# DLRM tower on one core: a software pipeline of two and a half slots in place of seven, with u augmented by a shift row and products turned in strides

## The chip, the cores and the metric

The kernel runs on one core of a Trainium2 chip. The metric is the device time of one execution in microseconds; before the change it was 198.19 us, the median of three runs (197.97 to 198.96). The profile is of one further execution, whose span from first to last instruction is 196.9 us.

## What is computed

512 samples, each with 26 table rows of 64 numbers and a dense vector of 256. The rows go through a layer norm of 128 channels, a mix of the 26 fields into 32, and another layer norm; with the dense vector's own normalised row they make 33 vectors of 128, whose pairwise products go into a linear layer with layer norm (384 of 512 outputs are used) and three dense layers.

```python
x = layer_norm(dense_t @ Wd.T, gd, bd)
y = layer_norm(jnp.einsum('bnd,ed->bne', sparse_t, Ws), gs, bs)
y = jnp.einsum('bne,pn->bep', y, Wsi)
y = layer_norm(y, gsi, bsi)
T = jnp.concatenate([x[:, None, :], jnp.swapaxes(y, 1, 2)], axis=1)
Z = jnp.einsum('bnd,bmd->bnm', T, T)
out = layer_norm(Z[:, TRIL_I, TRIL_J] @ Wl.T, gl, bl) * mask
h = jnp.maximum(jnp.concatenate([out, r_dense_t], axis=1) @ W_top1 + b_top1, 0.0)
h = jnp.maximum(h @ W_top2 + b_top2, 0.0)
y = h @ W_top3
```

## The kernel before, in words

The samples are cut into 8 chunks of 64, each of 13 tiles of 128 gathered rows (emb), and each chunk into 4 windows of 16 samples, so there are N = 32 windows. Eight windows (128 samples) are a block, and there are 4 blocks. GpSimd issues 104 indirect gathers, one per tile, three chunks deep (NBUF = 3); from chunk 3 on it waits until the rows of the chunk three back are scaled (L291 to L299).

Every engine runs its own loop over slots n, in order, and waits on semaphores. In slot n a window is at different stages, which are named by their lag:

- lag 0: TensorE turns the gathered rows (L752), ScalarE copies them (et, L580). One slot later they are multiplied by the Gram matrix of the centred weights (L799). VectorE makes qe (L405) and var (L412) from it, ScalarE std (L545), VectorE the reciprocal and es, the scaled rows (L499, L419). These are done in two groups a chunk, of 8 and 5 tiles.
- lag LC = 4: TensorE mixes the scaled rows into u (L818), one half of the window in partitions 0 to 63 of the bank, the other in 64 to 127. ScalarE copies both halves into u as fp32r numbers (L615).
- lag LV = 5: VectorE subtracts each fp32r copy from the bank into the other half of the partitions (L435), so that u holds the high and the low part. TensorE makes v (vp) in three fp32r passes: the shift rows (L850), then u by the high and by the low weights (L855). ScalarE squares it (vsq, L682).
- lag LV + 1 = 6: VectorE sums the squares (ss, L441), ScalarE takes the root (sd, L601), VectorE the reciprocal (L493), and writes T = v x r (L503).
- lag LG = 7: TensorE makes the products of the 33 vectors, 16 samples in one bank (L839), ScalarE copies them to zs one slot on (L557).

A block's last part starts when its eight windows are through, and is spread over eleven slots, block_at(n, 1) to block_at(n, 11): two VectorE transposes of zs into ZT (L426), a wrap copy and a repack by ScalarE (L565, L569), the turning of four tiles (L775) and of the 80 remaining features (L743) by TensorE, zf_hi, zf and zf_lo (L585, L586, L483), 12 fp32r passes and one fp32 product for the layer (L720, L897), its norm (L594, L596, L488, L676), turning (L762) and affine step (L636), and the dense layers (L724, L448, L620, L730, L608, L920, L628). h1d, the dense part of the first layer, is made in slots 1 to 4 (L863, L650); the weights are centred and split in slots 4 to 12 (L530 to L534, L667, L477). finish_x (L377 to L379) normalises the dense row in slot 1, pair_coefficients (L384 to L398) runs in slot 5, and ScalarE puts x into T at the first window of each chunk from slot 4 on (L643). SLOTS is 50. For the last block the steps are pulled closer, and keep_clock (L689) fills TensorE's waits with products that nobody reads.

## Time and profile before

| | |
|---|---|
| median of three runs | 198.19 us (197.97 to 198.96) |
| the profiled execution's span | 196.9 us |
| PE busy, instructions | 158.4 us (80%), 1936 |
| DVE busy | 140.1 us (71%), 295 |
| ACT busy | 115.5 us (59%), 318 |
| POOL busy | 101.8 us (52%), 108 |
| mean granted TensorE clock | 0.957 |

PE is TensorE, PEld its weight loads, DVE VectorE, ACT ScalarE, POOL GpSimd, SP SyncE; L503 is line 503 of the kernel. Busy time of PE is that of its records, which overlap: a busy PE is not PE at its peak. A granted clock of 1 is 2.4 GHz and 0.5 is 1.2 GHz. The profile gives one execution, so the time of a single operation is steady to some nanoseconds, while a start depends on everything ahead of it. The page's span is from the first to the last instruction; a run's time is measured around it.

### The profile page before, as it was taken

How to read it: one execution, taken by the hardware profiler on the slowest of the kernel's cores; microseconds unless marked ns; L12 is line 12 of the kernel's file. 1: busy time of each engine (PE TensorE's matmuls, PEld its weight loads, DVE VectorE, ACT ScalarE, POOL GpSimd, SP SyncE). 2: the span in 40 equal slices, each digit the busy share in tenths (PEclk: the TensorE clock that was granted, in tenths of full speed). 3: DMA queues.
4: the chain of work that ended last, by engine and by line, in shares of the span. 5: the costliest groups of instructions: out<-in, count | busy, mean ns of one | idle time of the engine just before them, and what ended most of it. 6: DMA issues, size and time to landing. Idle time of an engine off the chain costs nothing.

```text
span 196.9 us, 4815 instructions
## 1 busy us (share of the span) xinstructions
PE 158.4 (80%) x1936; PEld 117.8 (60%) x1936; DVE 140.1 (71%) x295; ACT 115.5 (59%) x318; POOL 101.8 (52%) x108
## 2 busy tenths in 40 slices
PE   0377486998785889868999599999869899889675
PEld 0233253886574656457876497787659767477363
DVE  2498637578786998999798899879889969530010
ACT  2115147768689656575757867766784775652511
POOL 2787777777777777777777777775000000000000
PEclk9999999559799999996999999999999999999999
DMA  4913511117311111111111111111000000000000
GB/s 133 298 29 85 197 27 28 30 27 226 98 25 28 27 30 27 30 27 30 25 31 24 30 27 30 27 30 30 0 3 0 3 2 3 0 3 0 0 0 0
DMA packets 6381, 8.22 MB, mean 42 GB/s; under 512 B 3380, under 2 KB 3895, under 8 KB 6232
## 3 DMA queue, kind: packets, MB, share of 16 engines
q0 software_dynamic: 3328, 3.41, 9.0%
q1 hardware_dynamic: 3032, 4.51, 7.3%
q8 instruction: 15, 0.25, 0.5%
q14 instruction: 6, 0.05, 0.1%
HBM read 7.92 MB, written 0.00 MB: 40 GB/s over the span
## 4 chain that ended last, share of the span: by engine, by line
DVE 31%; PE 24%; POOL 17%; ACT 14%; issue 9%; DMA 3%; SPq 0%; ACTq 0%
POOL emb L296 17%; DVE u L435 7%; DVE ss L441 6%; DVE T L503 6%; PE ps L724 5%; ACT u L615 4%; PE ps L720 3%; PE ps L730 3%; PE ps L818 3%; DVE es L419 2%; ACT zn L636 2%; DVE ZT L426 2%; DVE qe L405 2%; DMA emb<-in_tables,idx 2%; ACT sd L601 2%
## 5 line engine op out<-in xcount | busy, mean ns | idle before, releaser
L296 POOL DMA_INDIRECT emb<-in_tables,idx x104 | 101.6, 977 | 34.6 <-issue 31.4
L818 PE MATMUL ps<-mix,es 128*64 128x64 f32 (+5 forms) x320 | 28.0, 300 | 6.0 <-DVE es L419 5.8
L435 DVE TENSOR_TENSOR u<-ps,u 64x256 fp32r<-64x256 f32 x64 | 27.0, 421 | 3.7 <-ACT u L615 1.8
L818 PEld LDWEIGHTS ps<-mix,es 128*64 128x64 f32 x320 | 22.0, 147 | 11.4 <-DVE es L419 7.1
L615 ACT ACTIVATE u<-ps 64x256 fp32r<-64x256 f32 x64 | 23.8, 372 | 6.8 <-PE ps L818 5.5
L601 ACT ACTIVATE sd<-ss,eps 128x16 f32<-128x16 f32 x32 | 9.9, 308 | 28.9 <-DVE ss L441 28.9
L441 DVE TENSOR_REDUCE ss<-vsq 128x16 f32<-128x512 f32 x32 | 21.9, 686 | 3.6 <-ACT vsq L682 2.7
L503 DVE TENSOR_TENSOR T<-ps,r 128x512 f32<-128x512 f32 x32 | 22.1, 692 | 1.0
L682 ACT ACTIVATE vsq<-ps 128x512 f32<-128x512 f32 x32 | 19.0, 595 | 2.1 <-PE ps L855 1.5
L752 PE MATMUL ps<-const_sb,emb 128*128 128x128 f32 x56 | 12.9, 289 | 7.8 <-DMA emb<-in_tables,idx 7.8
L752 PEld LDWEIGHTS ps<-const_sb,emb 128*128 128x128 f32 x56 | 8.2, 149 | 18.3 <-DMA emb<-in_tables,idx 11.2
L799 PE MATMUL ps<-gram,et 128*128 128x128 f32 (+1 forms) x112 | 18.3, 283 | 0.0
L799 PEld LDWEIGHTS ps<-gram,et 128*128 128x128 f32 x112 | 16.4, 203 | 1.4 <-issue 0.9
L850 PE MATMUL ps<-sw,bs 128*128 128x512 f32 x32 | 17.2, 537 | 0.0
L839 PE MATMUL ps<-T 128*32 128x34 f32 x1024 | 15.3, 202 | 2.3 <-ACT zs L557 2.1
L724 PE MATMUL ps<-zn,w_sb 128*128 128x128 f32 x96 | 12.3, 280 | 4.4 <-ACT zn L636 4.4
L839 PEld LDWEIGHTS ps<-T 128*32 128x32 f32 x1024 | 11.7, 114 | 5.8 <-issue 3.7
L724 PEld LDWEIGHTS ps<-zn,w_sb 128*128 128x128 f32 x96 | 11.4, 192 | 6.3 <-ACT zn L636 6.2
L580 ACT ACTIVATE et<-ps 128x256 f32<-128x256 f32 (+1 forms) x32 | 11.5, 358 | 5.8 <-PE ps L752 5.7
L855 PE MATMUL ps<-u,wg_hi 128*128 128x512 f32 x32 | 13.4, 420 | 0.0
L855 PE MATMUL ps<-u,wg_lo 128*128 128x512 f32 x32 | 13.3, 417 | 0.0
L405 DVE TENSOR_TENSOR qe<-ps,emb 128x512 f32<-128x512 f32 (+1 forms) x16 | 9.5, 592 | 4.1 <-PE ps L799 3.6
(133 smaller groups left out, 253.1 us busy)
## 6 DMA issues: line engine op xcount, KB each, us to landing
emb<-in_tables,idx POOLq DMA_INDIRECT x104, 2.5
w_sb<-in_w SPq DMA_DIRECT2D x2, 512.0 KB, 5.4
wl_sb<-in_wlt SPq DMA_DIRECT2D x1, 1024.0 KB
w_sb<-in_w SPq DMA_DIRECT2D x1, 768.0 KB
dn<-in_dense_t SPq DMA_DIRECT2D x1, 512.0 KB, 5.1
const_sb<-in_consts SPq DMA_DIRECT2D x1, 425.0 KB, 3.0
wsi_sb<-in_wsi_rows SPq DMA_DIRECT2D x1, 208.0 KB, 3.8
wd_sb<-in_wdt SPq DMA_DIRECT2D x1, 128.0 KB, 3.9
```

Of the source, the lines that this page charges most:

```text
L296: nc.gpsimd.indirect_dma_start(emb[:, c % NBUF, t, :], None, tables, bass.IndirectOffsetOnAxis(ap=idx[:, at:at + 1], axis=0),).then_inc(ga ...
L435: nc.vector.tensor_tensor(u[to, m % 2, h, :], up[m % 2][at, 0:HP], u[at, m % 2, h, :].bitcast(F32), ALU.subtract).then_inc(u2_ok, 1)
L441: nc.vector.tensor_reduce(ss[:, m % 2, :], vsq[:, m % 2, :].rearrange("p (s q) -> p s q", s=WIN), AX.X, ALU.add).then_inc(ss_ok, 1)
L503: nc.vector.tensor_tensor(T[:, cm % 2, WIN * wm:WIN * (wm + 1), 2:C], vp[m % 2].rearrange("p (s q) -> p s q", s=WIN), r2[:, m % 2, :].unsq ...
L615: nc.scalar.activation(u[HALVES[h], m % 2, h, :], up[m % 2][HALVES[h], 0:HP], ACT.Copy).then_inc(u_copied, 1)
L682: nc.scalar.activation(vsq[:, m % 2, :], vp[m % 2], ACT.Square).then_inc(sq_ok, 1)
L724: last = nc.tensor.matmul(f_bank(k)[:, i * BLK:(i + 1) * BLK], w1_sb[:, kk, i * P:(i + 1) * P], zn[:, kk, :], start=(kk == 0), stop=(kk == 2))
L752: last = nc.tensor.transpose(etp[:, p - PAIRS[w][0], :], emb[:, c % NBUF, t0:t0 + 2, :].rearrange("p t d -> p (t d)"), ident)
L799: last = nc.tensor.matmul(qp[:, at:at + 2 - lone, :], et[:, p, :], gram[:, D * lone:], start=True, stop=True)
L818: last = nc.tensor.matmul(up[m % 2][part, PROJ * s0:PROJ * (s0 + ns)], es[:, cm % 2, t, :], mix[:, t, at:at + ns, :].rearrange("p b q -> p ...
L839: last = nc.tensor.matmul(gp[32 * j:32 * j + 32, at:at + C], T[:, cm % 2, s, 2:C], T[:, cm % 2, s, :], start=True, stop=True)
L855: last = nc.tensor.matmul(vp[m % 2], w, x, start=False, stop=(i == 1))
```

## The change

- Slots: window n is turned, copied, multiplied by the Gram matrix, and its rows scaled in slot n; mixed, copied, taken to channels and squared in slot n + 1; summed, scaled into T, multiplied and copied in slot n + 2. SLOTS is 34. The row groups are now one a window, of 4, 3, 3 and 3 tiles, and always two transposes and two Gram products a window (a group of 3 turns one tile twice).
- u: ScalarE copies both halves of the window into partitions 0 to 63 as fp32 numbers; partition 64 of u holds the mixed field sums, written once, and partition 64 of the weights (wga) the shift bs. v is one fp32 product with 65 rows. The subtractions, the shift pass and the preparation of both go away, and the banks of u and of the turned rows are one each.
- Products: rows of ZT are 35 long, so that all pairs are reached in strides; three tiles of stride 3 and one of stride 9 are turned, and the remaining features come in four products of 32 rows each (strides 1, 1, 36, 36) into one tile of 128 (zf5). The wrap and the repack go. VectorE's transposes are of 24 and 10 columns where they were 17 and 17. zf_lo is subtracted from the bank, in two halves.
- Blocks: the last part of a block takes offsets 0 to 7, starting in slot 10 for block 0; that of the last block stands behind the loop. The layer's product starts with the first two tiles.
- Weights: centring takes two operations a tile and not three, in slots 2 to 6; the split is in slots 7 to 10; finish_x is in slot 0, pair_coefficients in slot 3.
- GpSimd waits for the scaled rows by group and not by chunk.

The core of the diff: the loops over the slots in their order, and the functions whose operations change.

```diff
-                m = n - LV
-                if 0 <= m < N:
-                    dve.wait_ge(u_copied, 2 * (m + 1))
-                    for h, (at, to) in enumerate((HALVES, HALVES[::-1])):
-                        nc.vector.tensor_tensor(u[to, m % 2, h, :], up[m % 2][at, 0:HP],
-                                                u[at, m % 2, h, :].bitcast(F32), ALU.subtract).then_inc(u2_ok, 1)
...
+            for n in range(SLOTS):
+                if 0 <= n - 2 < N:
+                    squares_of_channels(n - 2)
+                k = block_at(n, 0)
+                if k is not None:
+                    turn_first(k)
+                k = block_at(n, 6)
+                if k is not None:
+                    add_dense(k)
+                if 0 <= n - 2 < N:
+                    scale_channels(n - 2)
+                k = block_at(n, 4)
+                if k is not None:
+                    scale_of_out(k)
+                if n < N:
+                    rows_by_gram(n)
+                    variance(n)
+                k = block_at(n, 0)
+                if k is not None:
+                    turn_second(k)
+                k = block_at(n, 1)
+                if k is not None:
+                    low_features(k)
+                if n < N:
+                    scale_rows(n)
+                if n == 0:
+                    finish_x()
+                if n == 3:
+                    pair_coefficients()
+                if n == 4:
+                    clear_turned()
+                if 0 <= n - WLM_SLOT < NQ:
+                    low_weights(n - WLM_SLOT)
...
+            def copy_u(m):
+                act.wait_ge(u_done, m + 1)
+                for h in range(2):
+                    nc.scalar.activation(u[0:D, m % 2, HP * h:HP * (h + 1)], up[D * h:D * h + D, 0:HP],
+                                         ACT.Copy).then_inc(u_copied, 1)
...
+            for n in range(SLOTS):
+                if 0 <= n - 2 < N:
+                    std_of_channels(n - 2)
+                if n < N:
+                    copy_turned(n)
+                if 0 <= n - 1 < N:
+                    copy_u(n - 1)
+                k = block_at(n, 1)
+                if k is not None:
+                    first_features(k)
+                    second_features(k)
+                k = block_at(n, 4)
+                if k is not None:
+                    std_of_out(k)
+                k = block_at(n, 5)
+                if k is not None:
+                    affine(k)
+                if n % NW == 1 and n < N:
+                    put_x(n // NW)
+                if n < N:
+                    std_of_rows(n)
+                k = block_at(n, 4)
+                if k is not None:
+                    scale_out(k)
+                if 0 <= n - 1 < N:
+                    square_channels(n - 1)
+                k = block_at(n, 6)
+                if k is not None:
+                    relu_first(k)
+                k = block_at(n, 7)
+                if k is not None:
+                    relu_second(k)
+                if 0 <= n - 2 < N:
+                    copy_products(n - 2)
+                k = block_at(n, 7)
+                if k is not None:
+                    copy_y(k)
...
+            def to_channels(m):
+                pe.wait_ge(u_copied, 2 * (m + 1))
...
+                nc.tensor.matmul(vp[m % 2], wga[:, :], u[:, m % 2, :], start=True, stop=True).then_inc(v_done, 1)
...
+            def turn_rest(k):
...
+                turn_tile(turn_b[k], 2)
+                turn_tile(turn_b[k], 3)
+                for j, (start, step) in enumerate(SHORT_AT):
+                    last = nc.tensor.matmul(five_bank[k][PROJ * j:PROJ * (j + 1), 2 * BLK:3 * BLK],
+                                            ZT[:, strided(start, step, PROJ)], ident, start=True, stop=True)
...
+            for n in range(SLOTS):
+                if n < N:
+                    turn_rows(n)
+                if 0 <= n - 1 < N:
+                    mix_rows(n - 1)
+                if n < N:
+                    by_gram(n)
+                k = block_at(n, 1)
+                if k is not None:
+                    turn_plain(k)
+                    turn_rest(k)
+                k = block_at(n, 2)
+                if k is not None:
+                    out_products(k, 3, 6)
...
+                k = block_at(n, 6)
+                if k is not None:
+                    first_layer(k, 2)
+                    first_layer(k, 3).then_inc(m1_done, 1)
+                k = block_at(n, 7)
+                if k is not None:
+                    second_layer(k, 0)
+                    second_layer(k, 1).then_inc(m2_done, 1)
+                if 0 <= n - 1 < N:
+                    to_channels(n - 1)
...
+                k = block_at(n, 4)
+                if k is not None:
+                    turn_out(k)
+                k = block_at(n, 5)
+                if k is not None:
+                    first_layer(k, 0)
+                    first_layer(k, 1)
+                if 0 <= n - 2 < N:
+                    products(n - 2)
+                k = block_at(n, 7)
+                if k is not None:
+                    third_layer(k)
...
+            turn_plain(LAST)
+            turn_rest(LAST)
+            out_products(LAST, 0, 12)
+            out_five(LAST)
+            keep_clock(6)
+            turn_out(LAST)
+            keep_clock(3)
...
```

The passes of the layer stand at offsets 1 to 3, three after v at offset 1, three before it and three after it at offset 2, two before it and one with the fp32 product after it at offset 3.

## Rows read from the trace of the kernel before

**Rows 1.** The page, busy time and share of the span by engine.

```profile
PE 158.4 (80%) x1936; PEld 117.8 (60%) x1936; DVE 140.1 (71%) x295; ACT 115.5 (59%) x318; POOL 101.8 (52%) x108
```

**Rows 2.** Timeline, VectorE: start and length in us, line, operation; windows 8 and 31.

```profile
75.28 0.69 DVE L503 TENSOR_TENSOR T<-ps,r 128x512 f32<-128x512 f32 x1
...
167.90 0.69 DVE L503 TENSOR_TENSOR T<-ps,r 128x512 f32<-128x512 f32 x1
```

**Rows 3.** Groups by line and shape: busy us, mean ns of one, idle before.

```profile
L435 DVE TENSOR_TENSOR u<-ps,u 64x256 fp32r<-64x256 f32 x64 | 27.0, 421 | 3.7 <-ACT u L615 1.8
...
L615 ACT ACTIVATE u<-ps 64x256 fp32r<-64x256 f32 x64 | 23.8, 372 | 6.8 <-PE ps L818 5.5 <-issue 0.5
...
L441 DVE TENSOR_REDUCE ss<-vsq 128x16 f32<-128x512 f32 x32 | 21.9, 686 | 3.6 <-ACT vsq L682 2.7
...
L682 ACT ACTIVATE vsq<-ps 128x512 f32<-128x512 f32 x32 | 19.0, 595 | 2.1 <-PE ps L855 1.5
...
L601 ACT ACTIVATE sd<-ss,eps 128x16 f32<-128x16 f32 x32 | 9.9, 308 | 28.9 <-DVE ss L441 28.9
...
L426 DVE STREAM_TRANSPOSE ZT<-zs 128x544 f32<-128x544 f32 x8 | 9.5, 1198 | 0.8 <-ACT zs L557 0.8
...
L580 ACT ACTIVATE et<-ps 128x256 f32<-128x256 f32 x24 | 9.3, 386 | 2.3 <-PE ps L752 2.2
...
L493 DVE RECIPROCAL r<-sd 128x16 f32<-128x16 f32 x32 | 7.8, 242 | 2.6 <-ACT sd L601 2.6
...
L405 DVE TENSOR_TENSOR qe<-ps,emb 128x320 f32<-128x320 f32 x8 | 3.9, 492 | 2.2 <-PE ps L799 1.9
...
L530 ACT ACTIVATE osq<-wl_sb 128x512 f32<-128x512 f32 x4 | 2.5, 615 | 0.0
```

**Rows 4.** One line's instructions: least, median and greatest ns, first and last start.

```profile
L296 POOL DMA_INDIRECT emb<-in_tables,idx x104: 940/944/2602, 3.6 to 135.7; - x104
...
L752 PE MATMUL ps<-const_sb,emb x56: 270/273/454, 14.1 to 141.8; 128*128 128x128 f32 x56
```

**Rows 5.** Timeline of the last 15 us.

```profile
182.52 1.02 PE L897 MATMUL ps<-wl,zf 80*128 80x512 f32 x2
...
183.58 0.60 ACT L594 ACTIVATE osq<-ps 128x512 f32<-128x512 f32 x1 [1.48 <-PE ps L897]
...
184.62 0.16 DVE L488 RECIPROCAL ost<-ost 128x1 f32<-128x1 f32 x1 [7.05 <-ACT ost L596]
...
186.04 1.15 ACT L636 ACTIVATE zn<-ps,vec 128x128 f32<-128x128 f32 x3 [0.64 <-PE ps L762]
...
187.25 2.94 PE L724 MATMUL ps<-zn,w_sb 128*128 128x128 f32 x24 [0.78 <-ACT zn L636]
...
190.23 0.69 DVE L448 TENSOR_TENSOR h1s<-ps,h1d 128x512 f32<-128x512 f32 x1 [5.44 <-PE ps L724]
...
190.96 0.63 ACT L620 ACTIVATE h<-h1s 128x512 f32<-128x512 f32 x1 [3.76 <-DVE h1s L448]
...
191.64 2.05 PE L730 MATMUL ps<-h,w_sb 128*128 128x128 f32 x16 [0.98 <-ACT h L620]
```

**Rows 6.** Timeline, five earlier stretches.

```profile
10.51 2.76 DVE L346 TENSOR_TENSOR mix<-wsic,const_sb 128x2496 f32<-128x2496 f32 x1
...
17.24 3.35 DVE L377 RECIPROCAL xr<-xsd 128x512 f32<-128x512 f32 x1 [0.41 <-ACT xsd L654]
...
23.22 1.88 PE L863 MATMUL ps<-dn,w_sb 128*128 128x512 f32 x4
...
86.49 0.61 PE L799 MATMUL ps<-gram,et 128*128 128x128 f32 x4
...
89.13 1.38 PE L818 MATMUL ps<-mix,es 128*64 128x96 f32 x10 [2.03 <-DVE es L419]
...
109.54 0.77 PE L818 MATMUL ps<-mix,es 128*64 128x64 f32 x10
...
110.24 0.46 PE L839 MATMUL ps<-T 128*32 128x34 f32 x32
```

More of the change, by code:

```diff
@@ L85, in pieces, with strided, pair_of, pairs @@
     return out
-def tower(nc, tables, ids, base, consts, wst, wsi_rows, gs, bs, gsi_pairs, gsi, bsi, wlt, wlx,
+def strided(start, step, count):
+    return slice(start, start + step * (count - 1) + 1, step)
+def pair_of(place):
+    c, q = divmod(place - FIRST, ROW)
+    return (c, q) if 0 <= c < PROJ and q < PROJ else None
+def pairs(w):
+    t0, t1 = GROUP[w]
+    out = [(t, t) for t in range(t0, t1 - 1, 2)]
+    return out + [(t1 - 2, t1 - 1)] * ((t1 - t0) % 2)
+def tower(nc, tables, ids, base, consts, wst, wsi_rows, gs, bs, pair_shifts, wlt,
           dense_t, wdt, gd, bd, gl, bl, w1, b1, w2, b2, w3, out):
@@ new lines, in scale_of_out, with add_dense @@
+            def scale_of_out(k):
+                dve.wait_ge(o_sd, k + 1)
+                nc.vector.reciprocal(ost[:, 2:3], ost[:, 1:2]).then_inc(o_r, 1)
+            def add_dense(k):
+                dve.wait_ge(m1_done, k + 1)
+                if k == 0:
+                    dve.wait_ge(hd_ok, 4)
+                nc.vector.tensor_tensor(h1s[:, :, :], l1_bank[k].rearrange("p (i b) -> p i b", i=4),
+                                        h1d[:, :, k * BLK:(k + 1) * BLK], ALU.add).then_inc(hs_ok, 1)
@@ new lines, in _ @@
+                if n < N:
[8 more added lines that the diff above has]
+                    low_weights(n - WLM_SLOT)
+            turn_first(LAST)
+            turn_second(LAST)
+            low_features(LAST)
+            scale_of_out(LAST)
+            add_dense(LAST)
@@ new lines, in scale_out, with affine @@
+            def scale_out(k):
+                act.wait_ge(o_r, k + 1)
+                nc.scalar.activation(on[:, :], o_bank[k][:, 0:USED], ACT.Copy, scale=ost[:, 2:3]).then_inc(on_ok, 1)
+            def affine(k):
+                if k == 0:
+                    act.wait_ge(ld_top, 16 * 6)
+                act.wait_ge(z_t, k + 1)
+                for i in range(3):
+                    nc.scalar.activation(zn[:, i, :], on_bank[k][:, i * BLK:(i + 1) * BLK], ACT.Identity,
+                                         bias=bl_c[:, i:i + 1], scale=gl_c[:, i:i + 1]).then_inc(z_c, 1)
@@ L684, in _ @@
+            first_features(LAST)
+            second_features(LAST)
+            std_of_out(LAST)
+            scale_out(LAST)
+            affine(LAST)
+            relu_first(LAST)
+            relu_second(LAST)
+            copy_y(LAST)
         @block.tensor
@@ L925, in layouts @@
+            last.then_inc(m1_done, 1)
+            keep_clock(3)
+            for i in range(2):
+                last = second_layer(LAST, i)
+            last.then_inc(m2_done, 1)
+            third_layer(LAST)
 def layouts(inputs):
```

949 lines of the change are left out of this document (414 added, 535 removed).

## The prediction, made before the changed kernel was run

> **What bounds the kernel now.** I read the page first: VectorE is busy 71% of the span and TensorE 80% [rows 1]. The writes of T, one per window, give the pace: window 8 is written at 75.28 us and window 31 at 167.90, so 92.6 us for 23 slots, 4.03 a slot [rows 2]. Next, which engine fills those 4.03 us. VectorE does two u subtractions (0.84), ss (0.69), r (0.24), T (0.69) and a quarter of a chunk's qe, var and es, which are of 512 and 320 columns (3 x (0.69 + 0.49) / 4 = 0.9), 3.4 us, and with a block's two transposes (2.4), h1s (0.69) and zf_lo, of the same width, over eight slots another 0.5: 3.9 of 4.03 [rows 2, 3, 5]. So before, VectorE's own work is the bound, and the depth of the pipeline hides every round trip: each engine finds its input ready. Close under it lies GpSimd: 104 gathers from 3.6 us to 135.7, 1.28 each or 4.17 for a window's 3.25 tiles, never held; the last transposes of gathered rows come at 141.8 [rows 4]. From T of window 31 to the end are 29 us of tail.
>
> **What goes.** The u subtractions leave VectorE: 0.84 us a slot, 27 us in all, and this is the bound. ScalarE loses the wrap and the repack. The three fp32r passes for v become one fp32 product: one such product in fp32 takes 1.02 us to its result (two records) [rows 5], two take 1.88, so 0.86 each in a row [rows 6], against three passes of 0.23 (estimated as a quarter of the fp32 one and a step) and their 0.17 to the result. TensorE's total stays. Slots fall from 50 to 34.
>
> **What comes: round trips inside a slot.** Now window n is turned, squared and scaled in slot n, mixed and taken to channels in n+1, normalised in n+2, on engines that run in order. Take the start of ss(n-2) as 0, and 0.04 us from one engine to the next (h1s starts at 190.23 for 0.69, the ReLU that waits for it at 190.96) [rows 5]. ScalarE: sd 0.73 to 1.04, copy of the turned rows to 1.46, then u(n-1), two copies of 0.37 to 0.39 with the step between them, to 2.27 [rows 3]. TensorE's v(n-1) waits for that: 2.33 to 3.35. ScalarE squares it, 3.38 to 3.98 [rows 3], and ss(n-1) starts at 4.02. The second chain: T(n-2) ends at 2.04; the gram product waits for the turned copy, 1.52 to 2.13 (0.61) [rows 6]; qe, var, std, reciprocal and es follow one another, 0.38 + 0.37 + 0.30 + 0.17 + 0.37 by interpolation between 320 and 512 columns (the two rows are 0.20 us apart) [rows 2, 3], to 3.9. A plain slot is thus 4.03 us: latency has taken the place of the 0.84 us, and the gain is gone before any block work.
>
> Every slot from 10 on has block work too, and it sits inside these chains. The transposes are 24 and 10 columns of 34, 1.68 and 0.70 us from 1.20 for 17 [rows 3]. By offset d in the block:
> - d0: the first transposes come ahead of r, the second ahead of es; T ends at 3.39, es at 5.66. Slot 5.7.
> - d1: TensorE turns four tiles and makes four short products (8 records at 0.12, from 24 records in 2.94 [rows 5]) ahead of v; ScalarE's copies, low_features and std queue behind them. 5.4.
> - d2 and d3: six passes (0.23 each), then three and the K=128 product of 0.86, around v. 4.4 and 4.2.
> - d4: std_of_out (1.04 up to the reciprocal's start [rows 5]) follows u's copies, and VectorE waits for it at 2.4 with qe, var, es behind; scale_out (0.6) then delays the squares. 6.3. TensorE waits from 3.6 to 5.7 in turn_out, with the next products queued behind.
> - d5: affine (1.16) ahead of std. 4.5.
> - d6: VectorE waits in add_dense for first_layer(k,2) and (k,3), which TensorE does only after that slot's gram product, so m1_done comes at about 4.1 where VectorE was free at 0.7; r, T, qe, var, es are all behind it. 7.7.
> - d7: second_layer (16 records, about 1.9) ahead of v; relu_second and copy_y ahead of the next sd. 5.8.
> The sum is 43.9 us a block, three blocks, where before took 8 x 4.03 = 32.2. GpSimd's 33.4 no longer limits: its wait for es(c-3) costs nothing while the pipeline is late.
>
> **The first ten slots.** finish_x stands in slot 0 behind es(0). I put its reciprocal, 3.35 us, at about 22 us (17.24 in before), since the 2.76 us of mix now come ahead of wdc and slot 0 ahead of finish_x [rows 6]; with the two operations after it xt is ready at 26.8. ScalarE's put_x waits for that in slot 1 with std(1) queued behind. Slot 2 starts at 28.5, slot 3 at 32.5. One centring of 1.5 us in slots 2 to 6 (an accumulating pass of 0.62, its read-out, a second pass of like length), the dense part's products and their copy in slots 1 to 4 (twice 0.86 and the result, 1.9, then 0.7), and pair_coefficients in slot 3 (eleven small operations, estimated from their widths at 2.7) give 42.3 for slot 4 [rows 3, 5]. Then sd of slots 5, 6 and 7 comes at 50.5, 56.8 and 61.8, with centring between one sd and the next (3.2 for the chain; 0.3 for the products' copy, 136 columns, taken like sd; 1.5; once 1.3 for sumx) [rows 3]. From slot 7 the two halves of a weight tile, 0.7 each, stand between two slots: 67.4, 73.2, and 78.6 for the start of slot 10. Not in the trace as such: bounds are 69 (before's T(8) at 75.28 less the part of slot 10 before T and some overlap) and 84 (half clock throughout). I take 78.6, nearest to the durations.
>
> **Sum.** 78.6 + 1.3 (the last weights in slot 10) + 2 x 43.9 + 30.4 (d0 to d5) + 5.2 (slot 32 has no new window, so no gram product ahead of first_layer) = 203.3 for slot 33. T(31) starts at 204.8. Tail from the slot's start: products copied 5.2, transposes to 7.8, turned tiles and short products to 9.2, twelve passes and the last product to 12.9, then as in rows 5: 183.58 to 186.04 for std, scale and turning (2.5), affine 1.2, first layer 3.0, add and relu 1.4, second layer 2.1, third, y and the issue 1.6, and 1.6 to the end. That is 26.4: 24.9 from T(31), against 29.0 in before, a gain of 4. Together 229.7 of span. The profiled span is 196.9 and the median 198.19, so 1.3 around it: 231.0. TensorE's clock: after an idle 2.03 us at 89.13 the passes took 1.38 us instead of 0.77 [rows 6], 1.2 instead of 2.4 GHz. d4 has a like pause in each block; in the slot after it the mix, gram and v cost about 1 us more on the chain. Three such pauses, 3 us. Forecast **234.0 us**. Its own range is 216 to 246: the start 9 less or 5 more, the slots 5% either way, the clock 0 to 8.
>
> Two places where the pages bear on it. The turned tiles are read in strides of 3 and 9 elements and the short ones of 36; no row here reads weights so, and I price them at the rows of contiguous ones, twice that as the upper end. The Trainium skill, "SBUF — State Buffer", section "Door 1: The DMA port swizzle", says that an access that goes to a new 16-byte line each time pays a penalty, which speaks against these strides; if each of the eight reads took twice its 0.12 us, four blocks would cost 4 us more, and the sum would be 238.
> The four short products write 32 partitions each; 32 such records of T take 0.46 us together [rows 6]. The Trainium skill, "TensorE: Matmul & The Clock Gate", section "Part 3: Packing small matmuls — row/col tiling", says that products with distinct groups of output columns run side by side, and the trace agrees in that row. By it the four cost 0.3 instead of 0.95 us, 2.6 us less in four blocks, 231.
>
> **Rivals.** (A) Half clock. TensorE's work is broken by a wait in nearly every slot, so the lower level could hold in half of them: gram 0.5 and v 0.8 more on the chain, 1.3 x 16 = 21 us, 252. For it: the pauses above, and the early slots; against: most of before's pauses of under 1 us cost nothing.
> (B) The late start, but block work overlapping as it did in before: 81.3 for T(8) + 92.6 + 24.9 + 1.3 = 200.1. For it: latencies may overlap where I queue them; against: add_dense and scale_of_out are hard waits in order.
> (C) Faster: gathers set the pace. If every slot stayed under 4.17 us and the start were caught up, slot 31 starts at the last landing, about 139.2, and 4.5 + 5.2 + 26.4 follow, 175.3, with the 1.3 around it 176.6. For it: VectorE's work falls to 3.1 us a slot. It decides once the 24 slots average less than about 3.9 us with my start; against it stands the plain chain of 4.03 alone. (D) The change does not do what it says: were the one fp32 product dearer than three passes, it would add its excess to each slot's chain; at 1.02 against 0.92 that is 0.1 us, 3 in all, inside the forecast's own range.
>
> **Numbers.** Forecast 0.70, A 0.13, B 0.10 (of it 0.02 within 0.5% and 0.02 faster), C 0.06, others slower 0.01. A measurement of this kernel tells 0.5% from no change. Faster 0.08, same 0.02, slower 0.90. The range leaves out C, most of B and the end of A: 208 to 252.
>
> **What would show it.** T(8) near 81 and T(31) near 205; per block gaps of 3.4 us on VectorE before h1s and 1.3 before ost; GpSimd with waits for es and the last gather after 139; a tail of 25 us. Wrong if VectorE's busy share rises, if T's are 4.2 apart with gathers the last releaser, or if h1s finds its product done.

## The result

| | before | changed kernel |
|---|---|---|
| median (all runs) | 198.57 us (197.97 to 199.28) | 243.75 us (240.79 to 247.79) |
| ratio | | 1.220, 95% interval 1.2135 to 1.2262 |
| span of the profiled execution | 196.9 | 245.9 |
| T of window 8, of window 31 | 75.28, 167.90 | 90.16, 221.97 |
| from T of window 31 to the end | 29.0 | 23.9 |
| mean granted TensorE clock | 0.957 | 0.82 |

The kernel is 22% slower. The profiled execution is the slowest of its four, 247.79 us, is left out of the ratio, and its pieces below add up to its own time; the four times go with their clocks (0.82, 0.838, 0.866 and 0.879 beside 247.79, 244.21, 243.29 and 240.79 us). The page of the changed kernel, with busy time by engine (it answers to rows 1) and the granted clock in 40 slices:

```profile
PE 201.9 (82%) x1949; PEld 130.4 (53%) x1949; DVE 123.4 (50%) x287; ACT 115.4 (47%) x322; POOL 101.4 (41%) x108
...
PEclk9995697765557985599587999979869997589799
```

VectorE has lost 17 us of work, and its share falls from 71% to 50%. TensorE has gained 44 us of records for about as many instructions (1949 where there were 1936): its records are longer where the clock digits say 5. The extra 49.0 us of span divide as 14.9 before T of window 8, 39.2 from there to T of window 31, and 5.1 given back by the tail.

The timeline of VectorE in the second block, one sum of squares (ss) a slot (columns as in rows 2; in brackets the idle before and what ended it), beside the two waits for block work:

```profile
142.80 0.68 DVE L388 TENSOR_REDUCE ss<-vsq 128x16 f32<-128x512 f32 x1
...
147.41 0.69 DVE L388 TENSOR_REDUCE ss<-vsq 128x16 f32<-128x512 f32 x1
...
151.96 0.69 DVE L388 TENSOR_REDUCE ss<-vsq 128x16 f32<-128x512 f32 x1 [0.31 <-ACT vsq L531]
...
159.95 0.16 DVE L429 RECIPROCAL ost<-ost 128x1 f32<-128x1 f32 x1 [1.45 <-ACT ost L571]
...
167.35 0.68 DVE L388 TENSOR_REDUCE ss<-vsq 128x16 f32<-128x512 f32 x1
...
171.78 0.69 DVE L435 TENSOR_TENSOR h1s<-ps,h1d 128x512 f32<-128x512 f32 x1 [3.75 <-PE ps L814]
...
175.12 0.69 DVE L388 TENSOR_REDUCE ss<-vsq 128x16 f32<-128x512 f32 x1
...
183.48 0.69 DVE L388 TENSOR_REDUCE ss<-vsq 128x16 f32<-128x512 f32 x1 [4.17 <-ACT vsq L531]
```

From one ss to the next is a slot. Offset 6 of the block is 167.35 to 175.12, and in it VectorE stands still for 3.75 us before h1s. Offset 7 is 175.12 to 183.48, the longest slot of the block, and its wait is for vsq, so for v. TensorE's timeline shows why:

```profile
173.80 0.44 PE L696 MATMUL ps<-const_sb,emb 128*128 128x128 f32 x2
...
175.20 0.78 PE L725 MATMUL ps<-mix,es 128*64 128x160 f32 x10 [0.96 <-DVE es L382]
176.48 1.12 PE L709 MATMUL ps<-gram,et 128*128 128x128 f32 x4 [0.50 <-ACT et L513]
177.38 3.73 PE L821 MATMUL ps<-h,w_sb 128*128 128x128 f32 x16
180.91 1.91 PE L739 MATMUL ps<-u,wga 65*128 65x512 f32 x2
182.75 0.46 PE L752 MATMUL ps<-T 128*32 128x34 f32 x32
```

TensorE waited in the slot before for T, then 0.96 us for es and 0.50 for et. Behind that the Gram product takes 1.12 us (0.61 in rows 6), the second layer 3.73 (2.05 in rows 5) and v 1.91 (a like product takes 1.02 in rows 5): 1.2 GHz in place of 2.4. The mean granted clock of offset 7 is 0.59.

### The profile page after: what moved, and what is told of

Same layout as the page of the kernel before. It is cut to its first block, busy times and chain, and to the rows that moved or that the text cites. A ratio compares the mean times of both kernels' runs of the same rounds, so it can differ in the third digit from the quotient of the medians.

```text
span 245.9 us, 4884 instructions
## 1 busy us (share of the span) xinstructions
PE 201.9 (82%) x1949; PEld 130.4 (53%) x1949; DVE 123.4 (50%) x287; ACT 115.4 (47%) x322; POOL 101.4 (41%) x108
## 3 DMA queue, kind: packets, MB, share of 16 engines
q1 hardware_dynamic: 2820, 4.51, 5.8%
## 4 chain that ended last, share of the span: by engine, by line
PE 64%; ACT 16%; DVE 15%; issue 2%; SPq 1%; DMA 1%; DVEq 0%
PE ps L739 12%; PE ps L709 8%; PE ps L725 6%; PE ps L814 6%; PE ps L797 6%; PE ps L891 5%; PE ps L752 5%; PE ps L821 4%; PE ps L906 3%; DVE ZT L406 3%; PE ps L696 2%; DVE T L396 2%; ACT u L524 2%; ACT wlc L506 1%; ACT et L513 1%
## 5 line engine op out<-in xcount | busy, mean ns | idle before, releaser
L739 PE MATMUL ps<-u,wga 65*128 65x512 f32 x64 | 43.5, 767 | 2.0 <-ACT u L524 1.9
L709 PE MATMUL ps<-gram,et 128*128 128x128 f32 (+1 forms) x128 | 26.6, 342 | 12.1 <-ACT et L513 11.9
L709 PEld LDWEIGHTS ps<-gram,et 128*128 128x128 f32 x128 | 21.2, 235 | 16.0 <-ACT et L513 14.4
L524 ACT ACTIVATE u<-ps 64x256 f32<-64x256 f32 x64 | 24.1, 376 | 9.8 <-PE ps L725 8.8
L518 ACT ACTIVATE std<-var,eps 128x3 f32<-128x3 f32 (+1 forms) x32 | 9.5, 297 | 29.2 <-DVE var L373 29.2
L394 DVE RECIPROCAL r<-sd 128x16 f32<-128x16 f32 x32 | 7.9, 248 | 27.9 <-ACT sd L535 27.9
L367 DVE TENSOR_TENSOR qe<-ps,emb 128x192 f32<-128x192 f32 (+1 forms) x32 | 11.9, 371 | 18.4 <-PE ps L709 18.0
L543 ACT ACTIVATE zs<-ps 128x136 f32<-128x136 f32 x32 | 9.0, 283 | 17.5 <-PE ps L752 17.3
L814 PEld LDWEIGHTS ps<-zn,w_sb 128*128 128x128 f32 x96 | 13.9, 226 | 4.1 <-ACT zn L583 3.2
L814 PE MATMUL ps<-zn,w_sb 128*128 128x128 f32 x96 | 14.7, 315 | 0.6 <-ACT zn L583 0.5
L739 PEld LDWEIGHTS ps<-u,wga 65*128 65x128 f32 x64 | 11.9, 226 | 5.1 <-ACT u L524 3.3
L513 ACT ACTIVATE et<-ps 128x256 f32<-128x256 f32 x32 | 11.9, 371 | 1.9 <-PE ps L696 1.5
```

The costliest lines, as they stand in the source:

```text
L524: nc.scalar.activation(u[0:D, m % 2, HP * h:HP * (h + 1)], up[D * h:D * h + D, 0:HP], ACT.Copy).then_inc(u_copied, 1)
L709: last = nc.tensor.matmul(qp[:, at:at + 2 - lone, :], et[:, m % 2, i, :], gram[:, D * lone:], start=True, stop=True)
L739: nc.tensor.matmul(vp[m % 2], wga[:, :], u[:, m % 2, :], start=True, stop=True).then_inc(v_done, 1)
L814: last = nc.tensor.matmul(l1_bank[k][:, i * BLK:(i + 1) * BLK], w1_sb[:, kk, i * P:(i + 1) * P], zn[:, kk, :], start=(kk == 0), stop=(kk = ...
```

## The experiments

The ratios are against runs of the kernel before on the same chip in the same set (199.43, 199.06 and 199.25 us; 198.57 in the set of the result). Times of different sets are therefore not compared below about 1 us. Where no ratio stands, the set gave none, or the kernel ran once. A plain slot is one without block work; a full clock is a granted clock of 1.0.

**1. The new u, in the kernel before.** Seven slots deep as before, but with the 65-row u and one fp32 product for v, which can be tried alone.

```diff
-                    for h, (at, to) in enumerate((HALVES, HALVES[::-1])):
-                        nc.vector.tensor_tensor(u[to, m % 2, h, :], up[m % 2][at, 0:HP],
-                                                u[at, m % 2, h, :].bitcast(F32), ALU.subtract).then_inc(u2_ok, 1)
...
+                    nc.tensor.matmul(vp[m % 2], wga[:, :], u[:, m % 2, :], start=True, stop=True).then_inc(v_done, 1)
```

> The kernel before with one part of the change alone: u in 65 rows and v in one fp32 product, so VectorE's two subtractions and the shift's preparation go, and the pipeline stays seven slots deep. Theory (in the deep pipeline VectorE's work is the bound, and the 65-row product is good in itself; only the short pipeline spoils it): VectorE's work falls from 3.9 to 3.1 us a slot, the slots follow the gathers at 4.17 us, the slots after the last gather take some 3.3 us; T of window 31 comes near 160 instead of 167.9, and the time is 188 to 194 us. Rival (the fp32 product or TensorE's own work is what made the change slow): 199 us or more.

196.95 us (194.96 to 197.95), ratio 0.985 (0.981 to 0.990): 1.5% faster, which lies between the theory (188 to 194) and the rival (199 or more). The windows view, 140 us to T of window 31, of this kernel and then of the one before:

```profile
core 0: us, PE busy (x) PEld busy (x) DVE busy (x) ACT busy (x) POOL busy (x), PEclk, DMA share, GB/s
140.00:166.00 26.00, 24.99 (x397) 17.42 (x395) 17.72 (x37) 18.21 (x53) 0.00 (x0) 1.00 0.01 3
```

```profile
140.00:168.00 28.00, 24.70 (x412) 19.22 (x408) 24.51 (x52) 18.79 (x55) 0.00 (x0) 1.00 0.01 2
```

VectorE's load does fall, 24.51 us to 17.72. What remains is TensorE, with work in 24.99 of 26.00 us where it was 24.70 of 28.00: it has the same work to do, and I read it as the next bound. T of windows 8 to 31 takes 89.7 us in place of 92.6. GpSimd is never held in either kernel and issues its last gather at about 138 us in this one, so up to there I read its 4.17 us a window (rows 4) as the limit; that was not tried.

**2. The products in strides, on top of that.** The strided turning, the new layout of ZT and its coefficients, without wrap or repack, added to experiment 1.

```diff
-                    nc.scalar.activation(zt[:, 2:C, PROJ:ROW], zt[:, 2:C, 0:WRAP], ACT.Copy).then_inc(zw_ok, 1)
...
-                        src = zp[:, QT * i:QT * (i + 1), :].rearrange("p q r -> p (q r)")
+                        src = ZT[:, strided(*TILE_AT[i], P)]
```

> The kernel before with two parts of the change: the 65-row u as in the earlier run, and the products turned in strides from rows of 35, without wrap and repack, with four short products in place of the one turned tile, in the old pipeline of seven slots. Theory (the parts are good in themselves): the wrap and the repack leave 1.3 us of the tail after the last window and 10 us of ScalarE's work, the short products and the wider last tile cost TensorE little: 1 to 3 us less than the 196.95 of the 65-row u alone, 194 to 196. Rival (strided reads of the weights are slow, or the work that goes was hidden): 197 or more.

197.46 us (194.82 to 198.49), ratio 0.984 (0.9785 to 0.989): the same as experiment 1. T of window 8 to 31 takes 89.1 us. The rival held, and its second reason: the wrap and the repack were hidden. In the tail of experiment 1 they run from 171.18 to 172.49 us, while TensorE is with the first layer of the block before from 170.43 to 173.37; the turning starts at 173.2 with them and at 173.3 without. So two parts of the change, in the old pipeline, give 1.6% between them, and the 22% belong to what is left: the short pipeline, with the block work in eight slots and the weights' preparation brought forward. These were not tried one by one in the old pipeline.

**3. The short pipeline without block work.**

```diff
-            return k if r == 0 and 0 <= k < LAST else None
+            return None
```

> The changed kernel without the block work inside the loop: the last part (turning, layer, norm, dense layers) is done once, behind the loop, for one block, and its result is written for all four. Theory (a plain slot is bound by two round trips of 4.03 us each): T of window 8 to T of window 31 takes 93 to 100 us where the changed kernel takes 132, 4.05 us a slot at full clock and up to 5.3 at half, the time is 205 to 213 us. Rival (engine work bounds a plain slot, some 3.2 us on VectorE or TensorE): 74 to 80 us for these 23 slots, 188 us.

206.24 us (201.62 to 213.65). T of window 8 to 31 takes 93.0 us. From 101.4 us on all slots but the last take 3.81 to 3.97, 3.85 on average; one of them:

```profile
124.42 0.69 DVE L388 TENSOR_REDUCE ss<-vsq 128x16 f32<-128x512 f32 x1
...
125.14 0.31 ACT L535 ACTIVATE sd<-ss,eps 128x16 f32<-128x16 f32 x1 [0.39 <-DVE ss L388]
125.36 0.36 ACT L513 ACTIVATE et<-ps 128x256 f32<-128x256 f32 x1
...
125.62 0.77 ACT L524 ACTIVATE u<-ps 64x256 f32<-64x256 f32 x2
...
125.77 0.66 PE L708 MATMUL ps<-gram,et 128*128 128x128 f32 x4 [0.54 <-ACT et L513]
126.44 1.12 PE L738 MATMUL ps<-u,wga 65*128 65x512 f32 x2
...
127.61 0.60 ACT L531 ACTIVATE vsq<-ps 128x512 f32<-128x512 f32 x1
127.79 0.36 DVE L382 TENSOR_TENSOR es<-emb,rstd 128x192 f32<-128x192 f32 x1
...
128.24 0.69 DVE L388 TENSOR_REDUCE ss<-vsq 128x16 f32<-128x512 f32 x1
```

This is the predicted round trip, each link directly behind the one before it: ss, sd, et, u, v, vsq, ss. es ends at 128.15 and vsq at 128.21, so the two chains end together, as computed. The pace is nearly that of before (92.6 us), and it leaves no room for block work. The other 38.8 us of the changed kernel's 131.8 are the block work in these chains, and what follows from it, the lower clock included. T of window 8 stands at 86.36 us, 11.1 later than before, though no block work is in the way: the start is long by itself.

**4. One slot more for v, in the kernel without block work.** v, the squares and all behind them one slot later.

```diff
-                if 0 <= n - 1 < N:
-                    to_channels(n - 1)
+                if 0 <= n - 2 < N:
+                    to_channels(n - 2)
```

> The kernel without block work in its loop (one block at the end; the first layer and all after it are left out for the other three blocks), and with v, its squares and all behind them one slot later, so SLOTS is 35. Theory: in a plain slot two round trips end together, VectorE's own order (ss, a wait of 0.38 for sd, r, T, qe, var, a wait of 0.36 for std, reciprocal, es: 3.73 us in rows) and the way through u, v and vsq (3.8); taking v's away leaves the other, plain slots go from 3.83 to 3.73 to 3.83 us, T of window 8 to 31 from 93.0 to 89 to 93 us. Rival: v's round trip alone binds; then slots fall to VectorE's busy time and steps, 3.2 to 3.4 us, and 23 slots take 74 to 80 us.

206.1 us (one run), T of window 8 to 31 in 86.8 us, plain slots of 3.77 to 3.97. The 86.8 is under the range, but not by the slots: window 8 is late in this kernel (93.11), since one more slot stands ahead of it, and windows 30 and 31 are quick at the end (2.5 and 2.0 us), as nothing enters behind them. In the middle a slot has gained 0.04 us. The theory, two chains of nearly equal length, holds for the size. The timeline shows what closes the slot now:

```profile
135.87 0.69 DVE L388 TENSOR_REDUCE ss<-vsq 128x16 f32<-128x512 f32 x1
...
137.22 0.66 PE L710 MATMUL ps<-gram,et 128*128 128x128 f32 x4 [0.51 <-ACT et L513]
...
137.72 1.08 PE L740 MATMUL ps<-u,wga 65*128 65x512 f32 x2
...
138.69 0.30 ACT L518 ACTIVATE std<-var,eps 128x3 f32<-128x3 f32 x1 [0.86 <-DVE var L373]
...
139.01 0.60 ACT L533 ACTIVATE vsq<-ps 128x512 f32<-128x512 f32 x1
...
139.65 0.69 DVE L388 TENSOR_REDUCE ss<-vsq 128x16 f32<-128x512 f32 x1
```

v ends at 138.80, but the squares stand in ScalarE's queue behind std, which waits for var and so for VectorE's whole order from ss on. std ends at 138.99, vsq starts at 139.01. The way through TensorE is only 0.2 us shorter: v needs u of the slot before now, yet TensorE still takes it behind the Gram product, which waits for et, which stands behind sd, which waits for ss. The trip is still closed, by the order of ScalarE's queue first and of TensorE's close behind.

**5. VectorE's order, changed.** As 4, with a window's rows scaled one slot later, right behind ss, and the Gram product ahead of the mix.

```diff
                     squares_of_channels(n - 3)
+                if 0 <= n - 1 < N:
+                    scale_rows(n - 1)
```

> As p_deep, and VectorE scales a window's rows (reciprocal, es) in the next slot, right behind ss, so that both waits for ScalarE's roots have work in them; the Gram product stands ahead of the mix. Theory: what binds is VectorE's order with two waits for a root in each slot; plain slots go to 3.2 to 3.4 us (VectorE's 2.9 for a group of three and steps, TensorE's products close under it), T of window 8 to 31 in 74 to 80 us. Rival: a third trip (ScalarE's order, or TensorE's) is as long, and the slots stay at 3.7 to 3.8.

274.8 us (one run) for the two edits together: both theory and rival missed, and widely. All slots from window 8 to 28 take 6.40 to 6.51 us, and TensorE is at 1.2 GHz in all of this stretch:

```profile
110.00:240.00 130.00, 113.45 (x1000) 66.45 (x998) 55.41 (x142) 49.27 (x147) 27.38 (x29) 0.50 0.05 9
```

```profile
155.12 0.69 DVE L388 TENSOR_REDUCE ss<-vsq 128x16 f32<-128x512 f32 x1 [3.26 <-ACT vsq L533]
...
156.06 0.36 ACT L513 ACTIVATE et<-ps 128x256 f32<-128x256 f32 x1
...
156.47 1.12 PE L710 MATMUL ps<-gram,et 128*128 128x128 f32 x4 [0.79 <-ACT et L513]
...
157.52 1.38 PE L726 MATMUL ps<-mix,es 128*64 128x96 f32 x10
...
158.83 2.08 PE L740 MATMUL ps<-u,wga 65*128 65x512 f32 x2
...
160.94 0.60 ACT L533 ACTIVATE vsq<-ps 128x512 f32<-128x512 f32 x1 [1.04 <-PE ps L740]
```

With the Gram product first, Gram, mix and v all stand between et and vsq: ss 155.12, et 156.06, Gram 156.47, mix 157.52, v 158.83, vsq 160.94, ss again at 161.58. I had looked at VectorE's waits and lengthened TensorE's part of the same trip. With the durations at 2.4 GHz (0.6, 0.8 and 1.0 us in place of 1.1, 1.4 and 2.1) it would by my estimate be about 4.3 us, so this order would lose even there; the other 2 us a slot are the clock. Whether VectorE's two waits can be filled with gain was thereby not answered.

**6. The clock.** Products that nobody reads in TensorE's waits: eight ahead of each Gram product in the first ten slots, two later (none at offset 2), two to eight at the waits of offsets 0 and 4 to 7. I call them the fill.

```diff
+            def fill(bank, times):
+                for _ in range(times):
+                    nc.tensor.matmul(bank[:, 0:P], ident, ident, start=True, stop=True)
...
+                if 1 <= n < N:
+                    pe.wait_ge(qe_done, n)
+                    fill(qp_bank, 8 if n < 10 else 0 if d == 2 else 2)
```

> The changed kernel with products that nobody reads in TensorE's waits (8 in each of slots 1 to 9, 2 to 4 in most later slots, 8 ahead of turn_out, 3 ahead of the products at offset 6 and of the third layer). Theory (the round trips inside a slot are the bound and the half clock only lengthens them): the granted clock rises from about 0.85 to 0.93 or more, and the time falls by 8 to 12 us, to 232 to 236, and no further. Rival 1 (the low clock is the main cause of the slowdown): it falls to 210 or less. Rival 2 (the clock is off the chain): no change, 241 to 246.

233.03 us (231.13 to 233.82), ratio 1.168 (1.157 to 1.178), mean granted clock 1.0, and a 9 in each of the 40 slices. The theory held: the time falls by 10.7 us and no further. T of window 8 to 31 is 121.3 us, and the wait for h1s is still there (15.9 us in four blocks, 18.3 without the fill). The 10.7 are what the clock gives back less what the fill itself takes. At the same granted clock of 1.0, offset 5 of the second block takes 5.04 us here and 4.27 in experiment 12, which has no fill; offsets 0, 3 and 6 take 5.32, 4.57 and 7.95, and 4.94, 4.16 and 7.77 in the changed kernel. That is 1.8 us a block and some 5 in all, so by this estimate the clock costs the changed kernel about 16 us.

**7. The add of h1s behind the variances**, in the changed kernel, so that r, T, qe and var no longer wait for the first layer.

```diff
                     variance(n)
+                k = block_at(n, 6)
+                if k is not None:
+                    add_dense(k)
```

> The changed kernel with add_dense moved on VectorE from ahead of T to behind var of the same slot. Theory (VectorE's wait of some 4 us for the first layer at offset 6 stands in the chain, with T, qe, var and es queued behind it): slot 6 of a block falls from 7.8 to 5.7 us, in the two blocks whose offset 6 has a new window, and a little in the third: 4 to 6 us less, 238 to 240. Rival (TensorE's work at offset 6 is the bound of that slot): under 1.5 us less, 242 to 245.

238.28 us (233.56 to 239.76), 5.5 less, as expected in size; its parts are other ones. The waits for L814 fall from 18.3 to 7.1 us in four blocks, and in the second block offset 6 from 7.77 to 5.92 us; but offset 7, in which the add does not stand, falls from 8.36 to 5.38: without the pause the clock is 1.0 there and its second layer takes 2.00 us, not 3.73.

**8. The norm of the layer's output behind everything** at offset 4 (std_of_out behind the squares, turn_out behind the products).

> The changed kernel with the norm of a block's output taken out of VectorE's and ScalarE's way at offset 4: scale_of_out behind es, std_of_out behind std_of_rows, turn_out behind the products. Theory (the waits at offset 4 stand in the chain, where VectorE waits 1.3 to 1.5 us for the root): that slot falls from 5.9 to about 5.0 us, and some of it comes back in the slot after, as turn_out now stands ahead of the next turned rows: 1 to 3 us less in three blocks, 240 to 243. Rival (waiting there costs nothing because the slot is bound by something else): no change beyond 0.5 us.

242.91 us (241.37 to 243.34), ratio 1.222 (1.218 to 1.226), the changed kernel's ratio again. Offset 4 falls from 5.95 to 5.20 us in each block; the ratio is not moved by it. Theory and rival are not parted by the time, which lies in the theory's range too. Offset 5 of the second block takes 4.68 us at a clock of 1.0, against 5.28 at a clock of 0.68 in the changed kernel and 4.27 at 1.0 in experiment 12. So at equal clock 0.4 of the 0.75 us come back in the slot after, as was expected, and the 0.3 a block that are left, 1 us in all, are less than the spread of these runs, 2 us.

**9. The changed kernel, one slot deeper for v.** The edit of 4, with the blocks' start one slot later.

> The changed kernel one slot deeper: v, its squares, T and the products each one slot later, so that v(n-2) no longer waits for the copies of the same slot and the squares are ready when their slot begins. Theory (depth is what hides the round trips): of the two chains of a plain slot one goes and the other of 3.8 stays, but at the offsets with TensorE work ahead of v the slot gets 0.3 to 1.5 us shorter; against one slot more at the end: 5 to 9 us less, 235 to 239. Rival (only the order inside the slots counts, not the depth): within 1.5 us of the changed kernel's 243.75.

240.07 us (234.15 to 241.08), between theory and rival, and spread over 7 us, so I go by the slots. In the third block the first four offsets are 4.97, 4.63, 4.37 and 4.18 us, and 4.95, 4.61, 4.38 and 4.15 in the changed kernel: not one is shorter by more than 0.01. What it gains comes from its start and from offsets whose clock differs. The trip stays closed as in experiment 4, here by TensorE's queue: at offset 1 of the third block et ends at 184.46 us, the Gram product starts at 184.52, the turned tiles follow, then v from 186.01 to 187.13, vsq at 187.17 and ss at 187.81.

**10. All of it**: 6, 7 and 8, and the centring of the weights ahead of std.

> The changed kernel with four edits together: the products in TensorE's waits, add_dense behind var, the output's norm out of the way at offset 4, and the centring of the weights between the copy of u and std, where ScalarE waits. Theory (the parts add up along one chain): 10.7 for the clock as measured, 5.5 for add_dense as measured, 2 and 3.5 for the others, 22 us less in all, 219 to 226. Rival (they overlap, since a slot relieved of one wait meets the next): 228 or more. In either case it stays behind the kernel before.

229.56 us (226.85 to 231.89), ratio 1.158 (1.1495 to 1.167): the rival. The centring gives next to nothing: slots 4 to 6 take 4.51, 6.57 and 6.14 us, and 4.41, 6.93 and 6.14 in experiment 6.

**11. Fill and add together.**

> The changed kernel with the fill products and with the add of h1s behind the variances. Theory: of the 5.5 us that the move of the add gave alone, 1.4 to 2.0 a block are VectorE's order and the rest was the clock of the slot behind the pause; beside the fill products the offsets 6 and 7 together go from 13.3 to 11.3 to 12.0 us, T of window 8 to 31 from 121.3 to 115 to 117, and the time to 227 to 229 us. Rival: the gain was the clock's alone, since the pause before h1s is what halves it; then offsets 6 and 7 stay near 13 and the time at 231 to 233.

233.17 us (231.5 to 235.83), ratio 1.176 (1.167 to 1.184). By the time the rival held, by offsets 6 and 7 the theory: in the second block they take 11.96 us together where experiment 6 has 13.33, and as much in the first; in the third, where no new window enters, offset 6 gains nothing (4.82 against 4.83). So the add gives twice 1.4, 2.7 us. But in the first block offsets 1 and 2 take 6.58 us each where experiment 6 has 4.60 and 4.37:

```profile
91.00:94.00 3.00, 3.00 (x14) 1.26 (x13) 1.78 (x6) 1.12 (x4) 2.39 (x3) 0.50 0.19 33
```

TensorE has work in all of these 3 us and still runs at 1.2 GHz. The fill that held the clock up in experiment 6 does not in this order, and that costs 4.2 us, more than the add gave; a start that is 2.8 us shorter (T of window 8 at 84.50 against 87.33), with nothing changed in it, stands against that. With the clock at 1.0 the same two offsets take 4.60 and 4.47 in experiment 10, and T of window 8 to 31 takes 117.6 us there.

**12. Three of the five products for the short features' weights left out.**

```diff
-                    for i in (0, 1) if n == W5_SLOT else (2, 3, 4):
+                    for i in (0,) if n == W5_SLOT else (NQ,):
```

> The changed kernel with three of the five products for the short features' weights left out (slots 7 and 8 make one each; the shift products behind them are then not those of the layer). Theory: these products stand at the end of TensorE's slots 7 and 8, ahead of the next window's turning, and were in no term of the start's sum; T of window 8 comes 2 to 4 us earlier (90.2 to 86 to 88) and the time is 240 to 242 us. Rival: the split of the weights on ScalarE and VectorE (0.72 and 0.75 one behind the other) holds the slots anyway; T of window 8 moves by under 1 us.

240.22 us (237.81 to 244.58), ratio 1.207 (1.198 to 1.215); T of window 8 at 84.55 us. Only a part is what was left out: slots 7 to 9 take 19.5 us and not 21.1. Another 5.6 us come from slots 4 and 5 (4.22 and 6.48, not 6.48 and 9.81), where nothing was changed: their clock happened to be 1.0, and 0.75 and 0.67 in the changed kernel. So 1.5 us for these products; that they take 2 to 4 missed.

## Why the prediction was right, and where it was not

The direction and the main mechanism came out, and the time (234.0 forecast, 243.75 measured) lies inside the forecast's own range of 216 to 246, near its upper end. It is 9.75 us from the forecast and 8.25 from the 252 of rival A. The working, step by step:

**The slots.** The second block, in us, ss to ss in the timeline:

| offset | 0 | 1 | 2 | 3 | 4 | 5 | 6 | 7 | sum |
|---|---|---|---|---|---|---|---|---|---|
| predicted | 5.7 | 5.4 | 4.4 | 4.2 | 6.3 | 4.5 | 7.7 | 5.8 | 43.9 |
| changed kernel | 4.94 | 4.61 | 4.55 | 4.16 | 5.95 | 5.28 | 7.77 | 8.36 | 45.6 |
| with fill (6) | 5.32 | 4.61 | 4.59 | 4.57 | 5.96 | 5.04 | 7.95 | 5.38 | 43.4 |
| clock 1.0, no fill | 4.94 | 4.61 | 4.55 | 4.16 | 5.95 | 4.27 | 7.77 | 5.38 | 41.6 |
| add moved (7) | 4.94 | 4.61 | 4.56 | 4.16 | 5.96 | 5.59 | 5.92 | 5.38 | 41.1 |

The fourth row is put together from slots at full clock without fill: the changed kernel's, with offset 5 of experiment 12 and offset 7 of experiment 7. Against it the eight predicted lengths miss by 0.8 at most, but six are too long, and their sum is too long by 2.3. (As listed they add up to 44.0, not 43.9.) The 43.4 with fill are nearer only because the fill takes time of its own. The plain slot, 4.03 predicted, is 3.85 (experiment 3). The two waits that were forecast, 3.4 and 1.3 us, are 3.75 and 1.45 (4.87, 3.75 and 4.19, and 1.27, 1.45 and 1.45 in the three blocks). Offset 6 is 7.77 by the chain that was written down, and moving the one add out of it removes what it should (experiment 7). Offsets 0 and 1 were priced too high. In offset 1 one term is in the timeline of the changed kernel:

```profile
144.63 0.66 PE L758 MATMUL ps<-const_sb,ZT 128*128 128x128 f32 x4
...
145.23 0.46 PE L772 MATMUL ps<-const_sb,ZT 128*32 128x128 f32 x8
```

The four short products (8 records) take 0.46 us, not the 0.95 of the sum. They lie beside one another. The Trainium skill, "TensorE: Matmul & The Clock Gate", section "Part 3: Packing small matmuls — row/col tiling", says this of products with distinct groups of output columns, and the trace agrees in kind: by it the term would have been 0.3, and the 0.46 are nearer to that than to 0.95. The turned tiles read in strides of 3 and 9 cost nothing on the path: a record takes 280 ns at full clock (experiment 6), the contiguous ones before took 273. Its weight load does take longer, 204 ns where it was 141, but loads lie beside the products. The Trainium skill, "SBUF — State Buffer", section "Door 1: The DMA port swizzle", speaks of a penalty for an access that goes to a new 16-byte line each time. It may be in these loads, and it is not seen in the time; the 4 us that were worked out from a doubled read did not come.

**The clock: the term that was mis-sized.** Three pauses of 1 us were allowed, 3 us in all, with 8 as the upper bound. The fill gives 10.7 us (243.75 to 233.03, experiment 6), and with the fill's own time added it is about 16, an estimate. The step's rule was a pause on TensorE and then 1.2 GHz, and where it was applied, at offset 4, it was near in this kernel: the clock of offset 5 is 0.58, 0.68 and 0.50 in the three blocks, and in the first two this costs 1.4 and 1.0 us (5.69 and 5.28, against 4.26 and 4.27 at full clock in experiment 12). What failed is that it was applied to this one place. (Nor does every such pause cost the clock: see the last section.) The clock fell in other stages too: in the start, where it was counted nowhere; in offsets 1 and 2 of the first block, which take 6.59 and 6.24 us where experiment 6 has 4.60 and 4.37; and in offset 7 behind the pause of offset 6, where second layer and v together took 5.6 us in place of 3. From the windows view of the changed kernel:

```profile
52.00:56.00 4.00, 2.22 (x16) 1.27 (x15) 0.50 (x2) 2.87 (x8) 3.04 (x4) 0.88 0.20 28
56.00:60.00 4.00, 3.99 (x43) 2.28 (x42) 2.37 (x6) 1.76 (x5) 2.83 (x3) 0.55 0.94 309
60.00:76.00 16.00, 15.09 (x109) 8.74 (x109) 6.93 (x17) 8.55 (x23) 12.26 (x13) 0.50 0.17 38
```

TensorE has work in 2.22 of 4 us, then falls to 1.2 GHz and stays there for 16 us in which it is nearly always busy. It does not come back as soon as there is work.

**The start.** Predicted 78.6 us for slot 10, measured 87.79, which is outside the bounds of 69 to 84 that the prediction gave. The signs named at its end, T of window 8 near 81 us and of window 31 near 205, missed by 9 and 17. Up to slot 4 it is right to 0.6 us (28.5, 32.5 and 42.3 predicted for slots 2, 3 and 4; 27.97, 33.06 and 42.87). From slot 4 to slot 10 it is 44.9 us in place of 36.3; with the fill 39.0, so 5.9 of the 8.6 are the clock. The products for the short features' weights, which stand ahead of the next window's turning in slots 7 and 8, were in no term of the sum; three of the five are worth 1.5 us (experiment 12).

**The tail**, 24.9 predicted from T of window 31, is 23.9, and 22.5 at full clock.

**The sum, and the luck in it.** Without a term for the clock the prediction was 231.0, and the kernel with fill, at full clock, takes 233.03. The parts are not as near as the sum. With fill T of window 8 stands at 87.33 us (81.3 predicted), the way from there to T of window 31 takes 121.3 (123.5) and the tail 22.5 (24.9), and some 5 us of the 121.3 are the fill's own. So the start and the clock were priced too low, the slots and the tail too high, and that 234.0 came within 10 us of 243.75 is in part luck. The stated range is narrower than its own terms, too: 231.0 with 5 for the start, 6 for the slots and 8 for the clock is 250, not 246.

**The rivals.** A, half clock, is nearer than its chance of 0.13 says. It priced 16 slots at the lower level at 21 us; of the 23 slots from slot 10 to 32 eight have a mean clock between 0.50 and 0.73, and the clock's price is about 16 by the estimate above, nearer to A's 21 than to the forecast's 3. Its direction was the forecast's own, so the two differ in this term alone. B, blocks overlapping at the old pace, needed 4.03 us a slot; no offset with block work reached it in the changed kernel, and even the kernel without block work takes 206. C, gathers as the pace, fell with it: GpSimd waits for es in this kernel, 15.4 us, and its last gather comes at 150.0. D, a dear fp32 product, was tried with the new u in experiment 1, where the two made the kernel faster; at full clock the product takes 1.02 us, as its like does in rows 5. (The 0.92 that D sets against it is 0.86 by the terms that the prediction gives for three passes.)

**Open** are why the start is longer than predicted by the 2.7 us that are neither the clock nor, beyond 1.5, the products of experiment 12; what each part of the block work and of the weights' preparation costs by itself; and whether the two waits for a root in VectorE's order can be filled.

## What to carry to other kernels

A pipeline's depth is a buffer for latency. Before you take slots out of it, write down the closed trip from an operation back to itself through all engines, with every engine's order in it: its length bounds the slot, however idle the engines are, and each operation put ahead of one of its links in any of those queues lengthens it. When a change puts waits on TensorE, price the clock of what comes behind each of them, in every stage of the kernel. And when you fill those waits to measure the clock's price, take off what the fill costs: compare slots that ran at the same clock with it and without it.

## What the runs showed of the hardware that was not expected

- TensorE stayed at 1.2 GHz through long stretches of nearly unbroken work: 15.09 us of records in 16 us and 6.59 in 6.59 (changed kernel, offset 5 of the third block), 113 of 130 us with a wait of 0.8 us in each 6.46 us slot (experiment 5). The kernel of experiment 4 has a wait of 0.5 us in each 3.8 us slot and kept 2.4 GHz. This suggests that an order that loses the clock once can keep itself there; it was not tried.
- The same wait was followed by either level. Ahead of the turning at offset 4 TensorE waits 1.55 us in both kernels below, and in both the slot up to there ran at 1.0; the Gram product behind it takes 1.12 us in the changed kernel and 0.66 in experiment 12:

```profile
161.60 0.55 PE L808 MATMUL ps<-const_sb,on 128*128 128x128 f32 x3 [1.55 <-ACT on L576]
...
164.57 1.12 PE L709 MATMUL ps<-gram,et 128*128 128x128 f32 x4
```

```profile
156.06 0.55 PE L808 MATMUL ps<-const_sb,on 128*128 128x128 f32 x3 [1.55 <-ACT on L576]
...
158.02 0.66 PE L709 MATMUL ps<-gram,et 128*128 128x128 f32 x4
```

- The same fill products gave a clock of 1.0 in one order and 0.97 in another (experiments 6 and 11), and 4.2 us hung on the difference.
- A weight load of a turned tile with a stride of 3 or 9 fp32 elements took 204 ns, a contiguous one 143 in the same kernel (experiment 6). The contiguous Gram matrix takes 192 as weights in the kernel before, so how much of the 204 is the stride is not settled.
